# One load for three small arrays, and another sequence of ScalarE's and VectorE's work in the first hidden stage of a routed low-rank network

**Trace summary.** One profiled execution on the slowest core, in us unless ns is written; L12 is line 12 of the kernel. 1 busy time (PEld: TensorE's weight loads), 2 busy tenths in 40 slices (PEclk: granted clock), 3 DMA queues, 4 the chain that ended last, 5 costly groups with the idle time before them and its releaser, 6 DMA issues.

```text
span 158.6 us, 2061 instructions; the slowest of 8 cores (155.0 to 158.6 us)
## 1 busy us (share of the span) xinstructions
PE 149.4 (94%) x761; PEld 91.8 (58%) x761; DVE 117.8 (74%) x223; ACT 63.0 (40%) x107; POOL 13.2 (8%) x12
## 2 busy tenths in 40 slices
PE   6959999993999999999999999999999999999991
PEld 2435545661665655674584485496478496685640
DVE  1434459999799898969999399769857879878411
ACT  3136952669877846410866603100500500502000
POOL 2000004200000000000050032041005000000000
PEclk9995999999599999999999999999999999999999
DMA  4999999999819889988989583271064027030303
GB/s 118 213 312 313 339 340 316 328 328 335 282 31 272 264 254 300 285 114 194 367 228 256 178 169 97 55 186 28 0 132 136 0 60 206 1 136 0 132 0 132
DMA packets 16346, 29.49 MB, mean 186 GB/s; under 512 B 1224, under 2 KB 9552, under 8 KB 16336
## 3 DMA queue, kind: packets, MB, share of 16 engines
q1 hardware_dynamic: 16336, 29.36, 63.2%
HBM read 25.16 MB, written 4.20 MB: 185 GB/s over the span
## 4 chain that ended last, share of the span: by engine, by line
PE 80%; DVE 9%; DMA 5%; ACT 3%; issue 1%; SPq 1%; DVEq 0%
PE ps L881 21%; PE ps L999 9%; PE ps L943 9%; PE ps L1003 9%; PE ps L947 9%; PE ps L948 9%; DMA slot<-xa 5%; PE ps L978 5%; PE ps L929 3%; PE ps L986 2%; DVE a_lo L579 2%; PE ps L932 1%; DVE agg_sum L590 1%; ACT slot L430 1%; DVE a_lo L573 1%; DVE prod L584 1%
## 5 line engine op out<-in xcount | busy, mean ns | idle before, releaser
L947 PE MATMUL ps<-b_hi,hg_lo 128*128 128x512 bf16 x64 | 24.8, 387 | 0.0
L948 PE MATMUL ps<-b_lo,hg_hi 128*128 128x512 bf16 x64 | 24.1, 377 | 0.0
L881 PE MATMUL ps<-a_hi,x_lo 128*128 128x512 bf16 x64 | 21.8, 402 | 0.0
L881 PE MATMUL ps<-a_lo,x_hi 128*128 128x512 bf16 x64 | 21.3, 395 | 0.0
L881 PE MATMUL ps<-a_hi,x_hi 128*128 128x512 f32 x64 | 19.3, 431 | 1.9 <-ACT a_hi L416 1.9
L475 ACT ACTIVATE z_hi<-z 128x512 fp32r<-128x512 f32 x8 | 4.6, 622 | 38.7 <-DVE z L681 38.7
L390 POOL TENSOR_TENSOR xb<-xb,bias_bc 128x1024 f32<-128x1024 f32 x4 | 9.6, 2407 | 82.7 <-DVE xb L657 82.7
L999 PE MATMUL ps<-q_hi,z_hi 128*128 128x512 f32 x64 | 15.8, 398 | 0.0
L943 PE MATMUL ps<-b_hi,hg_hi 128*128 128x512 f32 x64 | 15.7, 398 | 0.0
L1003 PE MATMUL ps<-q_hi,z_lo 128*128 128x512 bf16 x64 | 15.1, 388 | 0.0
L881 PEld LDWEIGHTS ps<-a_hi,x_hi 128*128 128x128 f32 x64 | 12.1, 202 | 4.9 <-ACT x_hi L414 2.5
(11 more groups left out here) (129 smaller groups left out, 233.8 us busy)
## 6 DMA issues: line engine op xcount, KB each, us to landing
raw<-q SPq DMA_DIRECT2D x8, 512.0 KB, 8.2
slot<-xa SPq DMA_DIRECT2D x7, 512.0 KB, 10.8
slot<-an SPq DMA_DIRECT2D x4, 512.0 KB, 17.0
slot<-b SPq DMA_DIRECT2D x4, 512.0 KB, 18.5
raw<-an SPq DMA_DIRECT2D x4, 512.0 KB, 10.1
raw<-b SPq DMA_DIRECT2D x4, 512.0 KB, 4.1
xb<-x SPq DMA_DIRECT2D x4, 512.0 KB, 9.0
x_phases<-x_ph SPq DMA_DIRECT2D x4, 512.0 KB, 4.4
```

What stands on the lines that cost most here:

```text
L881: return pe.matmul(ps[:, bank, :], w, v, start=(first and part == 0), stop=(final and part == 2))
L947: pe.matmul(ps[:, X1[t][h], :], upper(hg_lo[:, c, ts]), upper(b_hi[:, c, hs]), start=False, stop=False)
L948: return pe.matmul(ps[:, X1[t][h], :], upper(hg_hi[:, c, ts]), b_lo[:, c, hs], start=False, stop=(c == JC - 1))
```

**Old kernel.**

| | before |
|---|---|
| median of 3 (lowest, highest) | 158.72 us (158.42, 159.49) |
| the profiled execution, its span on the slowest core (7) | 160.33 us, 158.6 us |
| spans of cores 0 to 7 | 156.1, 156.7, 155.1, 157.7, 156.4, 155.0, 157.9, 158.6 us |
| mean granted TensorE clock of cores 0 to 7 | 0.989, 0.989, 1.000, 0.978, 0.989, 1.000, 0.978, 0.978 |
| busy share: TensorE (PE), VectorE, ScalarE, GpSimd | 94%, 74%, 40%, 8% |
| `mlp`, `rowvec`, `mixk` | 137.0 KB, 6.4 KB, 361.0 KB |
| data moved, 10 to 20 us, core 7 | 328 GB/s |
| ScalarE begins on slices 0, 1, 2, 3 of `xa`, core 7 | 5.25, 9.65, 11.87, 14.54 us |

**Computes.**

```python
# cond: a small MLP on the embedding mixes K=8 kernels into one 64x64 matrix a batch entry
h = gelu(embedding @ W0 + b0); h = gelu(h @ W1 + b1)
att = softmax(h @ W2 + b2)
agg_w = einsum('bk,koi->boi', att, weight); agg_b = att @ bias_k
xc = einsum('boi,bih->boh', agg_w, x) + agg_b[:, :, None]
# ffn: 64 experts of rank 16, the 16 best of each row by score, softmax gates
scores = xc @ Wr.T
top_vals, top_idx = top_k(scores, 16); G = scatter(softmax(top_vals))
hid = einsum('nd,krd->nkr', xc, A)
x = x + einsum('nkr,kdr->nd', hid * G[:, :, None], B) * 2
# then a grouped convolution over 9 taps, a context term, and a 1024x1024 integer-weight product
x = x + ((conv(x) + ctx + bias_c) @ (qw * sw).T + bias)
```

**Patch.** The three arrays `mlp`, `mixk` and `rowvec` become one, `params`, 128 rows high (`rowvec`, 8 rows high, is filled up with zeros: 204 columns, so 104 KB instead of 6.4 KB), loaded in one transfer behind slice 1 of `xa` and under one semaphore. TensorE issues 9 instead of 11 filler matmuls ahead of `step(0)`, and takes the MLP's first product behind `step(1)` and its second behind `step(2)`. ScalarE and VectorE do the same operations as before in another sequence: ScalarE's `bias_hi` and `sc_t`, and the sums and planes around them; VectorE's `bias_lo`, `s_pre` with `a_rest(7)`, `agg_rest` and `xa_rest(5)`.

```diff
-            sp.dma_start(mlp_sb[:, :], mlp).then_inc(mlp_in, 16)
             load("xa", 1)
-            sp.dma_start(rowvec_sb[:, :], rowvec).then_inc(rowvec_in, 16)
+            sp.dma_start(params_sb[:, :], params).then_inc(params_in, 16)
             load("xa", 2)
-            sp.dma_start(mixk_sb[:, :], mixk).then_inc(mixk_in, 16)
             load("xa", 3)
...
             xa_lead(0)
             xa_lead(1)
+            xa_lead(2)
             gelu(0)
-            xa_lead(2)
             xa_lead(3)
             gelu(1)
...
-            xa_lead(5)
             act.wait_ge(soft, 3)
             act.activation(l_exp[:, :], l_exp[:, :], ACT.Exp, accum_out=l_sum[:, :]).then_inc(soft_exp, 1)
+            xa_lead(5)
             xa_lead(6)
             xa_lead(7)
...
-            act.wait_ge(bias_terms_sb, 1)
-            act.activation(bias_hi[:, :, :], bias_terms[:, :, :], ACT.Copy).then_inc(bias_hi_sb, 1)
             a_lead(0)
             a_lead(1)
             a_lead(2)
+            act.wait_ge(bias_terms_sb, 1)
+            act.activation(bias_hi[:, :, :], bias_terms[:, :, :], ACT.Copy).then_inc(bias_hi_sb, 1)
             agg_lead(0)
             a_lead(3)
             a_lead(4)
+            row_sum(0)
             agg_lead(1)
             a_lead(5)
-            row_sum(0)
-            agg_lead(2)
             row_sum(1)
-            a_lead(6)
-            row_sum(2)
-            agg_lead(3)
             act.wait_ge(sc_t_ps, 1)
             act.activation(sc_t[:, :], ps[:, SC_T, :], ACT.Copy).then_inc(sc_t_sb, 1)
-            row_sum(3)
+            a_lead(6)
+            agg_lead(2)
+            row_sum(2)
             a_lead(7)
-            for t in range(T):
-                p_lead(0, t)
+            p_lead(0, 0)
+            p_lead(0, 1)
+            agg_lead(3)
+            p_lead(0, 2)
+            p_lead(0, 3)
             act.wait_ge(agg_b_ps, 1)
             act.activation(agg_b[:, :, :].rearrange("p t n -> p (t n)"), ps[:, AGG_B, :], ACT.Copy).then_inc(agg_b_sb, 1)
+            row_sum(3)
             b_lead(0)
...
-            xa_rest(5)
             dve.wait_ge(soft_exp, 1)
             dve.reciprocal(l_inv[:, :], l_sum[:, :]).then_inc(soft, 1)
...
+            xa_rest(5)
             dve.wait_ge(wr_hi_sb, 1)
...
-            dve.wait_ge(bias_hi_sb, 1)
-            dve.tensor_tensor(bias_lo[:, :, :], bias_terms[:, :, :], bias_hi[:, :, :].bitcast(f32), ALU.subtract).then_inc(bias_lo_sb, 1)
             a_rest(0)
...
             a_rest(4)
-            agg_rest(2)
+            dve.wait_ge(bias_hi_sb, 1)
+            dve.tensor_tensor(bias_lo[:, :, :], bias_terms[:, :, :], bias_hi[:, :, :].bitcast(f32), ALU.subtract).then_inc(bias_lo_sb, 1)
             mix_sum(3)
             a_rest(5)
+            agg_rest(2)
+            a_rest(6)
             dve.tensor_reduce(rsw[:, :], wr_raw[:, :, :].rearrange("p c k -> p k c"), AX.X, ALU.add).then_inc(rsw_sb, 1)
-            a_rest(6)
-            agg_rest(3)
-            p_rest(0, 0)
-            p_rest(0, 1)
             dve.wait_ge(s_pre_ps, 1)
             dve.tensor_reduce(s_pre[:, :, :], ps[:, SC_T, :].rearrange("p (t u k) -> p t k u", u=2, k=KX), AX.X, ALU.add).then_inc(s_pre_sb, 1)
             a_rest(7)
+            p_rest(0, 0)
+            p_rest(0, 1)
+            agg_rest(3)
             p_rest(0, 2)
             p_rest(0, 3)
...
-            keep_clock(11)
+            keep_clock(9)
             step(0)
-            pe.wait_ge(mlp_in, 16)
+            step(1)
+            pe.wait_ge(params_in, 16)
             pe.matmul(ps[:, SMALL, MLP:MLP + NB], mlp_sb[:, W0:W0 + HID], mlp_sb[:, EMB:EMB + NB], start=True, stop=True).then_inc(hid_ps, 1)
-            step(1)
+            step(2)
             pe.wait_ge(hid_sb, 1)
             pe.matmul(ps[:, SMALL, MLP + NB:MLP + 2 * NB], mlp_sb[:, W1:W1 + HID], h_mlp[:, 0, :], start=True, stop=True).then_inc(hid_ps, 1)
-            step(2)
             step(3)
```

More of the change, by code:

```diff
@@ L19, with adaln_ffn_core @@
 NCORES = 8
-def adaln_ffn_core(nc, x, xa, mlp, rowvec, mixk, wr, a1, an, b, q, conv_taps, sw, bias, out):
+def adaln_ffn_core(nc, x, xa, params, wr, a1, an, b, q, conv_taps, sw, bias, out):
     f32, f32r, bf16, i32 = mybir.dt.float32, mybir.dt.float32r, mybir.dt.bfloat16, mybir.dt.int32
@@ L31, in adaln_ffn_core @@
     NB = BT * T
-    NK = rowvec.shape[1] - C - P - T
+    NK = (params.shape[1] - (NB + 2 * P + 2) - (C + BT + P) - (C + P + T)) // (C + 4)
     ROWS = T * P
@@ L60, in adaln_ffn_core @@
     MIXK = BIAS_OWN + NK
+    MLPK = W2 + NK
     with ExitStack() as ctx:
@@ L158, in adaln_ffn_core @@
         assert stage_at[0] <= stage_end
-        mlp_sb = sb("mlp_sb", [P, NB + 2 * HID + 2 + NK], f32, early_at)
-        mixk_sb = sb("mixk_sb", [P, MIXK], f32, early_at)
-        rowvec_sb = sb("rowvec_sb", [NB, NK + C + P + T], f32, early_at)
+        params_sb = sb("params_sb", [P, params.shape[1]], f32, early_at)
+        mlp_sb = params_sb[:, 0:MLPK]
+        mixk_sb = params_sb[:, MLPK:MLPK + MIXK]
+        rowvec_sb = params_sb[0:NB, MLPK + MIXK:]
         h_mlp = sb("h_mlp", [HID, 2, NB], f32, early_at)
@@ L210, in sem @@
             return ctx.enter_context(nc.semaphore(name))
-        mlp_in, rowvec_in, mixk_in = sem("mlp_in"), sem("rowvec_in"), sem("mixk_in")
+        params_in = sem("params_in")
         x_in = [sem(f"x_in{t}") for t in range(T)]
@@ L390, in add_bias @@
                 pool.tensor_tensor(xb[:, t, :], xb[:, t, :], bias_bc[:, :], ALU.add).then_inc(x1_bias, 1)
-            pool.wait_ge(mixk_in, 16)
+            pool.wait_ge(params_in, 16)
             pool.wait_ge(att_own_sb, 2)
@@ L705, in _ @@
             xa_rest(4)
-            dve.wait_ge(rowvec_in, 16)
+            dve.wait_ge(params_in, 16)
             dve.wait_ge(logits_ps, 1)
@@ L726, in _ @@
             dve.tensor_copy(att[:, :, :], ps[:, SMALL, ATT:ATT + T * NK].rearrange("p (t k) -> p t k", k=NK)).then_inc(att_sb, 1)
-            dve.wait_ge(mixk_in, 16)
+            dve.wait_ge(params_in, 16)
             dve.wait_ge(att_sb, 1)
@@ L1021, in _ @@
             pe.wait_ge(l_of_sb, 1)
-            pe.wait_ge(mixk_in, 16)
             pe.matmul(ps[0:NB, SMALL, CTX:CTX + C], mlp_sb[:, EMB:EMB + NB], mixk_sb[:, CW:CW + C], start=True, stop=True).then_inc(ctx_ps, 1)
-            pe.wait_ge(rowvec_in, 16)
             pe.matmul(ps[:, SMALL, ATT:ATT + T * NK], rowvec_sb[:, SEL:SEL + P], l_of[:, :, :].rearrange("p t k -> p (t k)"),
@@ L1156 @@
                              sel.reshape(NB, P), of.reshape(NB, T)], 1)
+    rowvec = np.concatenate([rowvec, np.zeros((P - NB, rowvec.shape[1]), np.float32)], 0)
     padded = np.zeros((CO, CG, PH - 1 + 2 * PH), w.dtype)
@@ L1163 @@
     bands = bands.transpose(3, 2, 4, 0, 5, 1).reshape(P, 2 * NG * P)
-    shared = {"rowvec": rowvec, "mixk": mixk, "wr": wr, "a1": a1, "an": an.reshape(JC, P, L), "b": b, "q": qt,
+    shared = {"wr": wr, "a1": a1, "an": an.reshape(JC, P, L), "b": b, "q": qt,
               "conv_taps": bands, "sw": np.asarray(L1_ffn_sw).reshape(1, 1), "bias": np.asarray(L1_ffn_bias)[None, :]}
@@ L1175 @@
         inputs.append({"x": np.ascontiguousarray(rows.reshape(T, P, L)), "xa": np.ascontiguousarray(xa),
-                       "mlp": np.ascontiguousarray(mlp), **shared})
+                       "params": np.ascontiguousarray(np.concatenate([mlp, mixk, rowvec], 1)), **shared})
     nc = bacc.Bacc("TRN2", target_bir_lowering=False)
```

**Forecast.** The prediction took TensorE, 94% busy, to set the end. From 158.72 us it took 2.6 + 1.3 + 0.6 - 1.1 = 3.4 us, giving 155.3 us, range 153.4 to 157.9.

**Effect.** The edit saved 1.4% of the run time.

The changed kernel takes 157.25 us (median of 20 executions, 155.73 to 158.63). The kernel before, executed beside it, took 159.41 us (median of 18, 158.42 to 160.11), and the ratio of the two is 0.9855, with a 95% interval of 0.9827 to 0.9882: on 158.72 us, 2.3 us less (1.9 to 2.7). Executions in which some cores stood at a granted clock near 0.83 throughout (174 us and more a core), and those more than 1.5% above the fastest of their kernel (six of the 20, at 158.3 to 158.6 us), are left out of the ratios here, and the two experiments that had hardly any others are read by their cores at full clock, without a ratio; with the six counted the two medians give 0.9865.

What follows compares the result with a forecast made beforehand.

Steps and rivals of the forecast that it cites:

- TensorE's 2.6 us wait for sc_t: TensorE's one standstill between 11 and 46 us, until ScalarE has copied sc_t; the change was to remove all 2.6 us.
- the copy was what held the scores: Ahead of the transposes: ScalarE copies sc_t late, behind a plane of A and two row sums, not because scores are late.
- gives back 1.1 us: VectorE, without idle time ahead of 40 us, brings s_pre and the gates forward by less than TensorE; 1.1 us deducted.
- the 1 us in which VectorE stood idle between 40 and 44 us: VectorE's idle time at 40 to 44 us, with 1 us more at 64 to 68, takes up most of its lag.
- 1.3 us of slow clock: After the sc_t wait: 0.9 us saved in twelve matmuls and an estimated 0.4 in the small ones ahead of them.
- the unbroken run of TensorE begins 0.6 us earlier: TensorE's run from 15.4 us begins about 0.6 us earlier; step 1's slow clock hides under the wait for slice 2.
- the forecast 1.4: At the loads: slice 2 stands behind 602 KB instead of 143, 1.4 us later.
- not 0.4: At the loads: slice 1 no longer waits behind 137 KB, 0.4 us at 328 GB/s.
- its slower path: Late slice 2, step 2's slow clock (1.4 us), softmax holding VectorE 1 us, later gates: 160.5 us; slower by over 1%: 0.08.

Runs made afterwards that it cites:

- the two experiments that had hardly any others: Only the change's first half in the kernel before: full-clock spans 154.8 to 156.5 us; whole change, sum over Wr replaced by a short copy: median full-clock span 152.65 us.

**Why the prediction was right in direction and range, and its gain half again too large.**

The forecast was 155.3 us, 3.4 us less than 158.72; measured were 2.3 us less, a ratio of 0.9855 (0.9827 to 0.9882).

The main cause of the measured gain is a new place for two operations together: ScalarE copies the transposed scores (sc_t) ahead of a plane of A and a row sum, and VectorE takes their sum s_pre ahead of two remainder planes p_lo, which themselves waited for ScalarE. Both stand on the way to the small products that give the scores; from s_pre to the end a core at full clock takes 115.0 to 115.1 us before and after. With the new sequence from the planes of A on alone (the later half of the change), and the loads, the MLP and the softmax as before, the kernel took 0.9787 and, on a second chip, 0.9801 of the time before. With the copy put back in the whole change it took 1.0054 of it, and with only the copy moved in the kernel before 1.0024. No run moved s_pre alone; that its place is VectorE's part of the cause is read from the timelines: what stood ahead of it took 2.52 us, and s_pre came 21.04 us behind the softmax's first step before and 18.52 with the new sequence alone.

Point by point:

- That TensorE's 2.6 us wait for sc_t goes: right. But a wait of 0.9 us for s_pre came up behind it on every core, and what the scores gained on the softmax's first step was 1.9 us (21.04 to 19.17 us).
- That the copy was what held the scores: wrong. This is the step that failed. The prediction took VectorE's part only as something that gives back 1.1 us, and counted the 1 us in which VectorE stood idle between 40 and 44 us as room for that. Those 1.03 us were its wait for ScalarE's p_hi, and s_pre stood behind it. VectorE's place of s_pre was the other half of the cause: moved alone, the early copy left TensorE 1.1 us of waiting ahead of the transposes and 2.0 us ahead of the scores, and the time as it was. The 1.1 us given back lie near the 0.9 us that TensorE waited for s_pre after the change, but they were not worked out from what stands ahead of s_pre, so that nearness is luck.
- That 1.3 us of slow clock go behind the wait: right in kind, 1.1 us in size on the slowest core. The rest of the kernel behind s_pre took 115.8 to 116.2 us on six cores before and 115.0 to 115.1 on all after; the two that kept the clock before had nothing of it to gain. The Trainium skill, page "TensorE: Matmul & The Clock Gate", section "Part 1: The HAM clock gate", has two states of this gate, half and full clock, and the half one after idleness; the traces agree, with a granted clock of 0.61 over 40 to 44 us before (a mixture of the two, 1.2 and 2.4 GHz) and 1.00 after, where the engine had stood still 2.6 and 0.9 us.
- That the unbroken run of TensorE begins 0.6 us earlier: not shown, and the term falls. The softmax began at 19.41 us in the median core after and 19.18 before. On one chip it began at 20.39 with the whole change and at 19.31 with the old loads and the new later sequence alone; ScalarE began on slice 2 1.2 us later, near the forecast 1.4, and on slice 1 1.5 us earlier, not 0.4 (medians of the cores, 10.6 to 11.9 and 9.0 to 7.4 us), but the softmax's start is not earlier for it. The slowest core of a profile can show the contrary (21.43 to 20.23), since on it a slow clock in step 1 decides.
- What the sum left out: the first half of the change (the one load, the MLP behind steps 1 and 2, the softmax without a slice between) costs time. The softmax without a slice between, which the prediction named at 1 us on its slower path alone, costs VectorE a wait of 0.37 us for ScalarE's exponential. With the whole change s_pre comes 0.65 us later behind the softmax's first step than with the later sequence alone; with the softmax's sequence put back 0.27 us of it returned. At full clock the whole first half costs 0.85 us of a core's span (153.8 against 152.95 us on one chip), which the time of the slowest core does not show (156.82 against 156.55 us). The 160.5 us of that slower path are not the sum of the terms given for it: 158.7 + 1.4 + 1.0 is 161.1.
- The sum was built on one profiled execution whose slowest core had slow stretches twice (mean clock 0.978). How many such cores the kernel before has differs by chip: 2 of 96, 9 of 88 and 10 of 104 on three chips, where the slowest core of an execution had a median span of 156.5, 158.0 and 157.6 us, not 158.6. After the change none of 208 cores had two such stretches (none had a mean clock under 0.985), and one in nine still has one, 2.3 us long (156.1 against 153.8 us). So the 4.2 us between the two profiled spans are not the gain of the kernel.

VectorE's share of the span, 74% before and 76% after against 94% and 96% for TensorE, would not name it as the limit. The Trainium skill, page "Perfetto Trace Analysis", section "Optimization Strategy", says that the most contended engine can change from one regime of a kernel to the next. The traces agree: after the change VectorE is busy 3.97 of 4 us from 36 to 40 us, and with 0.87 us taken from its list there (the sum over Wr replaced by a short copy) the wait for s_pre went and s_pre came 0.87 us earlier.

Open: why the number of cores that fall to the low clock in the early steps differs from execution to execution. The arrival of slices 1 and 2 differs by core and execution, and no run held it fixed.

**What to carry to other kernels.**

When an engine waits for a small operation that stands late in another engine's list, look at the next wait on the same path before counting the first as gained: here the early copy alone gave nothing, since the sum behind it stood in a list of its own behind planes that nobody needed yet. Move the whole path together, and then measure a distance that is free of the start's scatter, as from the softmax's first step to the sum, which repeated within 0.05 us on most cores while the spans scattered by 1.3 us after and 3.6 us before. With eight cores and the slowest one deciding, build the sum on several cores and executions, not on the slowest core of one.

**What the runs showed of the hardware.**

- A wait of TensorE costs more again where the granted clock falls behind it, and equal waits do not all bring the fall: with the copy of sc_t put back in the whole change, all cores had the same 2.5 us of wait for it, and from s_pre to the end it was 116.2 to 116.3 us on the three at full clock and 117.7 to 117.9 us on the other five, 1.5 us more for the clock alone. In the kernel before, the clock fell behind waits of 2.6 to 3.1 us on six cores and stayed full behind 2.6 us on two. In the early steps of the whole change it fell behind 1.9 us on one core and stayed full behind 2.7 us on another of the same execution.
- The clock did not fall behind any of the 0.5 and 0.9 us waits for s_pre in the profiles: from s_pre on the distances are 115.0 to 115.5 us in the whole change and with its later sequence alone. It did behind some of the 2.0 us ones, with only the copy moved in the kernel before (two cores at 116.6, one at 118.3 us, five at 115.0 to 115.1).
- The same kernel, the later sequence with the old loads, kept the full clock on all of 32 cores on one chip and on 42 of 48 on another.
